# A transformer layer on eight cores: overflow scale, low parts, square sums and one attention tensor changed, and every engine's order rewritten

## The chip, the cores and the metric

The program runs on the 8 cores of one Trainium2 chip, each core on its own two of the 16 sequences, with no traffic between cores. The metric is device time in microseconds of the slowest core; lower is better.

## What is computed

One layer with layer norms behind its two halves, on x of 16 sequences x 256 positions x 256 features. The weights of the second half are quantized inside the kernel: groups of 64 weights share a scale (the mean magnitude, in bf16), and a weight becomes -scale, 0 or +scale.

```python
def attn(x):
    t_out = depthwise_conv3(x) + conv_b
    u, v = x @ Wu.T + bu, x @ Wv.T + bv
    gates = sigmoid(relu(x @ Wg1.T + bg1) @ Wg2.T + bg2)
    return t_out + (cumsum(u * gates, axis=1) * (v * gates)) @ Wu_T
def ffn(x):
    gate, up = split(x @ ternary_quant(w_gate_up).T)
    h = silu(gate) * up
    return (h * rsqrt(mean(h * h) + eps)) @ ternary_quant(w_proj).T
x = layernorm(x + attn(x))
x = layernorm(x + ffn(x))
```

## The kernel before, in words

Each core holds two sequences, b = 0 and 1, with features in the partitions for attention. SyncE (lines 168 to 172) loads x and Wu in two halves, then the gate weights with all small vectors behind them (`rest_in`), then the second sequence and Wv. GpSimd waits until the first half has landed and then issues six loads of 128 x 1024 FFN weights (`load_weights`, line 187), cast to bf16 on the way. Chunks 0 to 3 are gate and up weights, 4 and 5 the projection.

Attention: u, h1, gates and v are fp32 products on TensorE (L695 to L733); VectorE makes the convolution (`conv_middle`, `add_left_tap`, `add_right_tap`), the gated running sum and `times_v`; TensorE adds convolution (`conv_turned`) and `uv_products` in one PSUM bank per half sequence; `stats_y`, `aggregate_y`, `add_eps1` on VectorE, `root1` on GpSimd, `shift_y` on VectorE and `normalize1` on ScalarE make x1, the first layer norm. `turn_x1` turns it on TensorE, `round_x1` on ScalarE takes its fp16 part and `split_x1` (L504, VectorE) subtracts it from the bank for a low part `x1T_lo`.

Quantizing a chunk c: `magnitudes` (ScalarE or VectorE), `group_means` on TensorE, `round_scales` (ScalarE), `floor_scales` (VectorE), then `scale_less_magnitude` on TensorE (spread scales minus magnitudes, two banks of 512), `rest_of` twice on ScalarE, and `mask`, `magnitude`, `keep`, `give_sign` on VectorE, which leave the ternary weights `w_q`.

The overflow scale: h is multiplied by `alpha`, which the RMS norm takes out again, so that it fits fp16. `all_means` (32 small matmuls, L783) and a chain of `top_of_partition`, `turn_top`, `top_of_all`, `spread_top`, `floor_top` find the largest group scale, and `hidden_scale` on GpSimd (L191) raises it to the power -2.

FFN: `gate_up(b, p)` is 16 matmuls on fp16 halves of x1 (L805), for four pairs p; then `silu_gate` (ScalarE), `make_h` (VectorE, waits for `alpha`), `round_h` and `square_h` (ScalarE), `split_h` (VectorE); `down(b, p, t)` is four matmuls (L817). `add_square` sums the four squares of a sequence on VectorE (L526; three additions each), `square_sums` (L828) and `root_rms` make the norm. The tail is `add_ffn`, `stats_z`, `aggregate_z`, `add_eps2`, `root2` (GpSimd), `shift_z`, `normalize2` and the stores. A function `add_square` on GpSimd (DMA with addition) exists already but isn't called, and `GATHERED = (0, 0)`.

The order of every engine is written out by hand as a list of calls; each engine works its list strictly in order, so a call that waits holds back all calls behind it. The eight PSUM banks are given as call arguments; extra `pe.wait_ge` lines between calls guard a bank's reuse.

```python
pool.dma_start(sq[:, b, 0], sq[:, b, p], accum_op=ALU.add).then_inc(sq_gathered[b], 16)
```

Of the kernel before, what the change touches and what calls it, by code (L numbers as in the profile page):

```python
# [8 lines left out]
ALU = mybir.AluOpType  # L9
# [9 lines left out]
P = 128  # L19
# [22 lines left out]
S_WG1, S_WG2, S_SMALL = 0, KD * DH, KD * DH + R  # L42
S_ALL = S_SMALL + C_ALL
TOP_SCALE = 4.0

SCALED = ((0,), (1, 2), (3,), (4, 5))
SET = {c: i for i, cs in enumerate(SCALED) for c in cs}

GATHERED = (0, 0)
# [3 lines left out]
def build_program():  # L53
    nc = bass.Bass("TRN2", target_bir_lowering=False)
    d_xu = nc.dram_tensor("xu", [KD, P, L + R], F32, kind="ExternalInput").ap()
    d_rest = nc.dram_tensor("gate_and_small", [P, S_ALL], F32, kind="ExternalInput").ap()
    d_x1 = nc.dram_tensor("x1", [P, KD, L], F32, kind="ExternalInput").ap()
    d_wv = nc.dram_tensor("wvT", [P, KD, R], F32, kind="ExternalInput").ap()
# [3 lines left out]
    with ExitStack() as ctx:  # L62
# [11 lines left out]
        neg_ident = sb("neg_ident", [P, P], BF16)  # L74
        spread = sb("spread", [P, 4, P], BF16)
        group_mean = sb("group_mean", [P, QUAD], BF16)
        group_heads = sb("group_heads", [P, 2], BF16)
        warm_in = sb("warm_in", [P, P], BF16)
        ones_col = sb("ones_col", [P, 1])
        ones_row = sb("ones_row", [1, P])  # L80
        minus_half, minus_two = sb("minus_half", [P, TT]), sb("minus_two", [P, 1])
        scale_floor = sb("scale_floor", [P, 1])
# [4 lines left out]
        xu = sb("xu_sb", [P, KD, L + R])  # L87
        rest_in = sb("rest_sb", [P, S_ALL])
        wg1T = rest_in[:, S_WG1:S_WG2].rearrange("p (k h) -> p k h", k=KD)
        wg2T = rest_in[:, S_WG2:S_SMALL]  # L90
        small = rest_in[:, S_SMALL:S_ALL]
# [10 lines left out]
        top_col, top_row, top_all = sb("top_col", [P, 1]), sb("top_row", [1, 1]), sb("top_all", [P, 1])  # L102
# [26 lines left out]
        def halves(ap):  # L129
# [4 lines left out]
        xu_in, rest_landed, wv_in, x1_in = sems("xu_in", KD), sem("rest_landed"), sem("wv_in"), sem("x1_in")  # L134
# [27 lines left out]
        CONSTS = 11  # L162
# [22 lines left out]
        def _(pool):  # L185
# [44 lines left out]
            hidden_scale()  # L230
            root_rms(0)
# [7 lines left out]
        def _(act):  # L239
# [16 lines left out]
            def floor_top(bank):  # L256
                act.wait_ge(top_spread, 1)
                nc.scalar.activation(top_all[:], psum[:, bank, 3 * P:3 * P + 1], ACT.Identity,
                                     bias=scale_floor[:]).then_inc(top_floored, 1)
# [40 lines left out]

            def silu_gate(b, p, bank):
# [25 lines left out]
            act.wait_ge(rest_landed, 16)  # L327
# [6 lines left out]
            bias_u(1, 5)  # L334
            tanh_gates(1, 6, 7)
            magnitudes(1)
            round_scales(0, 2)
            magnitudes(3)
            rest_of(0, 0, 6)
            round_scales(1, 2)  # L340
            rest_of(0, 1, 7)
            magnitudes(5)
            round_scales(2, 2)
            rest_of(1, 0, 6)
            rest_of(1, 1, 7)
            rest_of(2, 0, 2)
            rest_of(2, 1, 6)
            normalize1(0, 0, 0)
            rest_of(3, 0, 7)
            normalize1(0, 1, 1)  # L350
            rest_of(3, 1, 2)
            round_scales(3, 6)
            normalize1(1, 0, 4)
            round_x1(0, 0)
            normalize1(1, 1, 5)
            floor_top(3)
            rest_of(5, 0, 7)
            rest_of(5, 1, 1)
            round_x1(1, 2)
            scale_eps()  # L360
            silu_gate(0, 0, 6)
            silu_gate(0, 1, 5)
            rest_of(4, 0, 0)
            rest_of(4, 1, 7)
            round_h(0, 0)
            square_h(0, 0)
# [614 lines left out]
```

## Time and profile before

| what | us |
|---|---|
| median of 3 runs | 64.95 (64.3 to 65.07) |
| the profiled execution's own time | 64.33 |
| span of its slowest core (core 1) | 62.5 |
| spans of all eight cores | 60.8 to 62.5 |
| busy on core 1: PE / DVE / ACT / POOL | 53.1 / 51.9 / 36.2 / 13.1 |

A span runs from a core's first to its last instruction. The profiled execution's own time is 1.8 above its slowest span; this is start and end outside the instructions. All rows below are of that execution, and of core 1 where they name no core.

### The profile page before, as it was taken

The numbers are of one execution on the slowest core, as the hardware profiler recorded it, in microseconds if no ns is written. First come the engines' busy times: TensorE is split into PE (matmuls) and PEld (weight loads), VectorE is DVE, ScalarE is ACT, GpSimd is POOL, SyncE is SP. The second block draws the span as 40 slices with busy tenths as digits, with TensorE's granted clock in tenths as the row PEclk, the third lists the DMA queues.
The fourth block names the chain that finished last, engine by engine and source line by source line (L and its number), as shares of the span: only waits on it lengthen the run. The fifth ranks groups of instructions, "written<-read, shape, count | busy, mean of one in ns | idle before, by whom it ended". The sixth has DMA issues, their size and how long they took to land.

```text
span 62.5 us, 1464 instructions; the slowest of 8 cores (60.8 to 62.5 us)
## 1 busy us (share of the span) xinstructions
PE 53.1 (85%) x400; PEld 40.3 (65%) x400; DVE 51.9 (83%) x129; ACT 36.2 (58%) x72; POOL 13.1 (21%) x22
## 2 busy tenths in 40 slices
PE   0999999999899999991999999999999998992000
PEld 0987667858448566250578968898888986880000
DVE  2550899994999999899979998988999999989620
ACT  3600495855199434998771389299998890200820
POOL 1009980000000050220590000000000024066510
PEclk9999999999999999999558999999999999999985
DMA  0699997999960000000000000000000000000063
GB/s 0 140 266 206 192 157 123 156 153 161 150 118 3 0 0 0 0 5 0 10 0 0 0 0 0 0 0 10 5 0 0 0 0 0 0 0 0 1 232 103
DMA packets 2166, 3.42 MB, mean 55 GB/s; under 512 B 240, under 2 KB 880, under 8 KB 2160
## 3 DMA queue, kind: packets, MB, share of 16 engines
q0 software_dynamic: 864, 1.57, 17.4%
q1 hardware_dynamic: 1296, 1.78, 11.4%
q8 instruction: 3, 0.05, 0.3%
q14 instruction: 3, 0.02, 0.1%
HBM read 4.40 MB, written 0.52 MB: 79 GB/s over the span
## 4 chain that ended last, share of the span: by engine, by line
PE 58%; DMA 18%; issue 8%; DVE 6%; POOL 4%; POOLq 1%; DVEq 0%
PE banks L805 24%; DMA w_bf<-wffn 13%; PE banks L817 11%; PE banks L747 6%; PE banks L773 5%; PE banks L774 5%; DMA xu_sb<-xu 5%; PE banks L828 3%; PE banks L756 1%; PE banks L783 1%; DVE w_keep L423 1%; PE banks L763 1%; POOL spread L223 1%; POOLq L62 1%; DVE w_scale L410 1%
## 5 line engine op out<-in xcount | busy, mean ns | idle before, releaser
L805 PE MATMUL banks<-x1T_hi,w_q 128*128 128x256 f16 x64 | 14.9, 282 | 0.0
L805 PE MATMUL banks<-x1T_lo,w_q 128*128 128x256 f16 x64 | 14.8, 280 | 0.0
L253 ACT ACTIVATE w_rest<-banks 128x512 bf16<-128x512 f32 x12 | 6.9, 596 | 2.3 <-PE banks L774 2.2
L817 PE MATMUL banks<-w_q,hT_hi 128*128 128x256 bf16 x32 | 7.4, 272 | 0.2 <-issue 0.2
L817 PE MATMUL banks<-w_q,hT_lo 128*128 128x256 bf16 x32 | 7.4, 272 | 0.0
L805 PEld LDWEIGHTS banks<-x1T_hi,w_q 128*128 128x128 bf16 x64 | 6.5, 102 | 1.0
L805 PEld LDWEIGHTS banks<-x1T_lo,w_q 128*128 128x128 bf16 x64 | 6.5, 101 | 1.0
L305 ACT ACTIVATE silu<-banks 128x512 f32<-128x512 f32 x8 | 4.8, 596 | 4.1 <-PE banks L805 4.0
L199 POOL TENSOR_TENSOR rms_inv<-rms_base,minus_half 128x2 f32<-128x2 f32 x2 | 2.2, 1076 | 20.7 <-ACT rms_base L319 20.7
L773 PE MATMUL banks<-w_scale,spread 128*128 128x512 bf16 (+1 forms) x12 | 4.8, 401 | 1.6 <-DVE w_scale L410 1.6
L509 DVE SCALAR_TENSOR_TENSOR hT<-banks,alpha,silu 128x512 f32<-128x512 f32 x8 | 5.9, 745 | 0.3 <-ACT silu L305 0.3
L514 DVE TENSOR_TENSOR hT_lo<-hT,hT_hi 128x512 f16<-128x512 f32 x8 | 5.5, 682 | 0.0
L309 ACT ACTIVATE hT_hi<-hT 128x512 f16<-128x512 f32 x8 | 4.9, 630 | 0.4 <-DVE hT L509 0.4
L195 POOL TENSOR_TENSOR rstd<-veps,minus_half 128x2 f32<-128x2 f32 x2 | 1.7, 862 | 16.0 <-DVE veps L495 16.0
L774 PE MATMUL banks<-w_abs,neg_ident 128*128 128x512 bf16 x12 | 5.0, 413 | 0.0
L313 ACT ACTIVATE sq<-hT 128x512 f32<-128x512 f32 x8 | 4.9, 628 | 0.0
L281 ACT ACTIVATE uT<-banks,rest_sb 128x256 f32<-128x256 f32 x4 | 1.7, 471 | 5.5 <-PE banks L695 4.6
L244 ACT ACTIVATE w_abs<-w_bf 128x1024 bf16<-128x1024 bf16 x3 | 3.2, 1057 | 2.8 <-DMA w_bf<-wffn 2.8
L419 DVE TENSOR_TENSOR w_mag<-w_abs,w_rest 128x1024 bf16<-128x1024 bf16 x6 | 4.1, 680 | 0.4 <-ACT w_rest L253 0.2
L187 POOL DMA_DIRECT2D w_bf<-wffn x6 | 3.4, 581 | 4.0 <-DVE restart L573 4.0
L415 DVE TENSOR_TENSOR w_keep<-w_rest,w_abs 128x1024 bf16<-128x1024 bf16 x6 | 4.1, 678 | 0.0
L427 DVE SCALAR_TENSOR_TENSOR w_q<-w_bf,w_keep 128x512 uint32<-128x512 uint32 x6 | 4.1, 677 | 0.0
(102 smaller groups left out, 109.8 us busy)
## 6 DMA issues: line engine op xcount, KB each, us to landing
w_bf<-wffn POOLq DMA_DIRECT2D x6, 256.0 KB, 8.8
xu_sb<-xu SPq DMA_DIRECT2D x2, 256.0 KB, 3.0
out<-out_tok SPq DMA_DIRECT2D x4, 128.0 KB, 2.1
xT_second<-x SPq DMA_DIRECT2D x1, 256.0 KB, 5.0
wvT_sb<-wvT SPq DMA_DIRECT2D x1, 256.0 KB, 5.7
rest_sb<-gate_and_small SPq DMA_DIRECT2D x1, 199.5 KB, 4.1
```

The lines of the kernel that those rows point to most:

```text
L253: nc.scalar.activation(w_rest[:, c, s * BANK:(s + 1) * BANK], psum[:, bank], ACT.Copy).then_inc(w_rest_made[c], 1)
L305: nc.scalar.activation(silu[:, p], psum[:, bank], ACT.Silu).then_inc(silu_made[b], 1)
L309: nc.scalar.activation(hT_hi[:, b, p], halves(hT[:, b, p]), ACT.Copy).then_inc(h_hi[b], 1)
L313: nc.scalar.activation(sq[:, b, p], hT[:, b, p], ACT.Square).then_inc(sq_made[b], 1)
L415: nc.vector.tensor_tensor(w_keep[:, c], w_rest[:, c], w_abs[:, c], ALU.is_lt).then_inc(w_parts_made[c], 1)
L419: nc.vector.tensor_tensor(w_mag[:, c], w_abs[:, c], w_rest[:, c], ALU.add).then_inc(w_parts_made[c], 1)
L509: nc.vector.scalar_tensor_tensor(hT[:, b, p], psum[:, bank], alpha[:, 0:1], silu[:, p], ALU.mult, ALU.mult).then_inc(h_made[b], 1)
L514: nc.vector.tensor_tensor(hT_lo[:, b, p], halves(hT[:, b, p]), hT_hi[:, b, p], ALU.subtract).then_inc(h_lo[b], 1)
L773: nc.tensor.matmul(psum[:, bank], spread[0:rows, j], w_scale[0:rows, SET[c]], start=True, stop=False)
L774: nc.tensor.matmul(psum[:, bank], neg_ident[:], w_abs[:, c, s * BANK:(s + 1) * BANK], start=False, stop=True).then_inc(w_diff_mm[c], 1)
L805: last = nc.tensor.matmul(halves(psum[:, (gate_bank, up_bank)[s]])[:, kk], w[:, kd, s, kk * P:(kk + 1) * P], part[:, b, kd], start=(kd == ...
L817: last = nc.tensor.matmul(psum[:, bank, 0:D], part[:, b, p, kk, t * P:(t + 1) * P], w[:, (p % 2) * 2 + kk], start=(p == 0 and kk == 0 and ...
```

## The change

It does these things:

- Loads: attention's five loads come from one DRAM tensor, each block contiguous; the small vectors move from the gate-weight load to the second x/Wu load, so their readers wait for `xu_in[1]`.
- Overflow scale: the group-scale maximum goes. ScalarE squares the floored scales of the three gate/up sets (`square_scales`), squares them again with a sum along the row (`sum_fourth_powers`), TensorE sums over partitions (`sum_norms`), ScalarE copies (`copy_norm`), and GpSimd takes the power -0.5.
- Low part of x1: TensorE subtracts the rounded part in the bank (`less_rounded_x1`, one 512-column matmul), and ScalarE copies out the rest (`low_x1`). `split_x1` on VectorE goes.
- `scale_less_magnitude` does both banks in one call: two spread matmuls on 32 rows each, placed at different rows of the array, then two with the negative identity, now fp16.
- Squares of sequence 0: products 1 and 2 are added to product 0 by two DMAs with addition, issued by GpSimd, the second waiting for the first; VectorE keeps one addition (p = 3).
- `hold`: 17 matmuls on zeros, whose result nobody reads, ahead of the first `gate_up`.
- All five orders and the banks are new. The FFN takes all four pairs of sequence 0, then those of sequence 1, then the projections; before, the two sequences were mixed. VectorE's `gate_u(1)` stands behind `magnitudes(2)`, ScalarE's `tanh_gates(1)` behind `magnitudes(1)`. Some semaphores are merged.

The diff, cut to its core:

```diff
-GATHERED = (0, 0)
+GATHERED = (3, 0)
...
+    widths = [L + R, L + R + C_ALL, KD * DH + R, KD * L, KD * R]
+    d_attn = nc.dram_tensor("attention", [P * sum(widths)], F32, kind="ExternalInput").ap()
...
+            sp.dma_start(xu_and_small[:, 0:L + R], d_xu0).then_inc(xu_in[0], 16)
+            sp.dma_start(xu_and_small[:, L + R:], d_xu1).then_inc(xu_in[1], 16)
+            sp.dma_start(wg[:], d_wg).then_inc(wg_in, 16)
...
             def hidden_scale():
-                pool.wait_ge(top_floored, 1)
-                nc.gpsimd.tensor_tensor(alpha[:], top_all[:], minus_two[:], ALU.pow).then_inc(alpha_ready, 1)
+                pool.wait_ge(norm_copied, 1)
+                nc.gpsimd.tensor_tensor(alpha[:], norm_all[:], minus_half[:, 0:1], ALU.pow).then_inc(alpha_ready, 1)
...
             hidden_scale()
+            add_square(0, 1)
+            add_square(0, 2)
             root_rms(0)
...
+                nc.scalar.activation(scale_sq[0:rows], w_scale[0:rows, i], ACT.Square).then_inc(scales_squared[i], 1)
...
+                nc.scalar.activation(scale_sq[0:rows], scale_sq[0:rows], ACT.Square,
+                                     accum_out=norm_cols[0:rows, i:i + 1]).then_inc(norm_made[i], 1)
...
+                nc.scalar.activation(x1T_lo[:, b], halves(psum[:, bank]), ACT.Copy).then_inc(x1_lo[b], 1)
...
+                nc.tensor.matmul(psum[:, bank], neg_ident[:], x1T_hi[:, b].rearrange("p k t -> p (k t)"), start=False,
+                                 stop=True, skip_group_check=True).then_inc(x1_rest[b], 1)
...
+                for s in range(2):
+                    j = 2 * SCALED[SET[c]].index(c) + s
+                    rows = slice(j * QUAD, (j + 1) * QUAD)
+                    nc.tensor.matmul(psum[:, (first, second)[s]], spread[rows, j], w_scale[rows, SET[c]], start=True,
+                                     stop=False, tile_position=(j * QUAD, 0))
+                for s in range(2):
+                    nc.tensor.matmul(psum[:, (first, second)[s]], neg_ident[:], w_abs[:, c, s * BANK:(s + 1) * BANK],
+                                     start=False, stop=True).then_inc(w_diff_mm[c], 1)
```

The new orders around the FFN's start. ScalarE, from the last magnitudes:

```python
magnitudes(5); round_scales(2, 7); rest_of(1, 0, 3); normalize1(0, 0, 5); rest_of(1, 1, 2)
round_scales(3, 4); normalize1(0, 1, 6); rest_of(2, 0, 7); rest_of(3, 0, 5); rest_of(2, 1, 3)
rest_of(3, 1, 2); round_x1(0, 7); square_scales(2); normalize1(1, 0, 0); low_x1(0, 7)
sum_fourth_powers(2); normalize1(1, 1, 1); rest_of(5, 0, 5); rest_of(4, 0, 4); rest_of(5, 1, 3)
silu_gate(0, 0, 2); copy_norm(7); round_x1(1, 1); rest_of(4, 1, 6); scale_eps(); silu_gate(0, 1, 5)
```

TensorE, from v of the second sequence (waits on banks left out):

```python
v_products(1, 3); uv_products(0, 0, 5); scale_less_magnitude(0, 4, 2); uv_products(0, 1, 6)
group_means(3, 7); group_means(4, 4); uv_products(1, 0, 0); scale_less_magnitude(1, 3, 2)
uv_products(1, 1, 1); group_means(5, 4); scale_less_magnitude(2, 7, 3)
scale_less_magnitude(3, 5, 2); scale_less_magnitude(4, 4, 6); turn_x1(0, 7)
scale_less_magnitude(5, 5, 3); less_rounded_x1(0, 7); hold(17, 2); gate_up(0, 0, 2, 0)
sum_norms(7); turn_x1(1, 1); gate_up(0, 1, 5, 4); less_rounded_x1(1, 1); gate_up(0, 2, 3, 2)
gate_up(0, 3, 7, 6); gate_up(1, 0, 5, 0); gate_up(1, 1, 1, 4); gate_up(1, 2, 3, 2); gate_up(1, 3, 7, 6)
```

VectorE, from the magnitudes of chunk 2 to the first `make_h`, and around the square that waits for the DMAs:

```python
magnitudes(2); gate_u(1); times_v(0, 0, 7); floor_scales(0); times_v(0, 1, 7); running_sum(1)
...
mask(5); magnitude(5); make_h(0, 0, 0); mask(4); make_h(0, 1, 4); keep(5); split_h(0, 0)
...
split_h(0, 3); make_h(1, 1, 4); add_square(0, 3); make_h(1, 2, 2); add_square(1, 1); make_h(1, 3, 6)
add_square(1, 2); split_h(1, 0); add_square(1, 3); split_h(1, 1); add_ffn(0, 0, 5); split_h(1, 2)
stats_z(0, 0); split_h(1, 3)
```

## Rows read from the trace of the kernel before

**Rows 1.** Span and granted clock of three of the eight cores.

```profile
core 1: 62.5 us, clock 0.957
...
core 3: 60.8 us, clock 0.989
...
core 7: 61.8 us, clock 0.978
```

**Rows 2.** Busy time by stretch, core 1: engines in the order PE, PEld, DVE, ACT, POOL.

```profile
28.00:32.00 4.00, 2.65 (x12) 1.58 (x11) 4.00 (x9) 3.21 (x7) 1.67 (x1) 0.73 0.02 4
...
32.00:36.00 4.00, 4.00 (x33) 3.35 (x32) 3.54 (x7) 1.40 (x3) 0.66 (x1) 0.84 0.00 0
```

**Rows 3.** The chain that ended last, in order of time: start, length, what.

```profile
36.98 8.73 PE banks L805 x80
...
59.67 0.41 DVE out_tok L554
```

**Rows 4.** Timeline of TensorE: start, us, work, idle before.

```profile
20.29 0.38 PE L773 MATMUL banks<-w_scale,spread 128*128 128x512 bf16 x1
...
20.50 0.38 PE L774 MATMUL banks<-w_abs,neg_ident 128*128 128x512 bf16 x1
...
21.14 1.99 PE L747 MATMUL banks<-xu_sb,goT 128*128 128x256 f32 x8
...
25.16 0.39 PE L773 MATMUL banks<-w_scale,spread 64*128 64x512 bf16 x1
...
25.48 0.39 PE L774 MATMUL banks<-w_abs,neg_ident 128*128 128x512 bf16 x1
...
29.49 0.38 PE L773 MATMUL banks<-w_scale,spread 128*128 128x512 bf16 x1 [1.34 <-DVE w_scale L410]
...
31.70 0.42 PE L805 MATMUL banks<-x1T_hi,w_q 128*128 128x256 f16 x1
...
56.27 0.27 PE L817 MATMUL banks<-w_q,hT_lo 128*128 128x256 bf16 x1
```

**Rows 5.** Timeline of VectorE.

```profile
6.15 0.44 DVE L575 TENSOR_SCALAR bg_half<-rest_sb 128x2 f32<-128x2 f32 x1 [1.88 <-DMA rest_sb<-gate_and_small]
...
15.41 0.43 DVE L404 TENSOR_SCALAR w_abs<-w_bf 128x1024 uint16<-128x1024 uint16 x1 [0.87 <-DMA w_bf<-wffn]
...
34.51 1.29 DVE L423 TENSOR_TENSOR w_keep<-w_mag,w_keep 128x1024 bf16<-128x1024 bf16 x2
...
32.70 0.69 DVE L504 TENSOR_TENSOR x1T_lo<-banks,x1T_hi 128x512 f16<-128x512 f32 x1 [0.46 <-ACT x1T_hi L299]
...
36.32 0.74 DVE L509 SCALAR_TENSOR_TENSOR hT<-banks,alpha,silu 128x512 f32<-128x512 f32 x1
...
57.14 0.47 DVE L531 SCALAR_TENSOR_TENSOR z<-banks,rms_inv,x_tok 128x256 f32<-128x256 f32 x1
```

**Rows 6.** Timeline of ScalarE.

```profile
13.30 1.06 ACT L244 ACTIVATE w_abs<-w_bf 128x1024 bf16<-128x1024 bf16 x1 [0.63 <-DMA w_bf<-wffn]
...
36.71 1.08 ACT L253 ACTIVATE w_rest<-banks 128x512 bf16<-128x512 f32 x2
...
41.64 1.14 ACT L313 ACTIVATE sq<-hT 128x512 f32<-128x512 f32 x2
```

**Rows 7.** Timeline of GpSimd.

```profile
22.52 1.03 POOL L195 TENSOR_TENSOR rstd<-veps,minus_half 128x2 f32<-128x2 f32 x1 [13.32 <-DVE veps L495]
...
30.33 2.33 POOL L191 TENSOR_TENSOR alpha<-top_all,minus_two 128x1 f32<-128x1 f32 x1 [3.43 <-ACT top_all L258]
...
59.02 0.54 POOL L210 TENSOR_TENSOR rstd<-veps,minus_half 128x1 f32<-128x1 f32 x1 [0.39 <-DVE veps L544]
```

**Rows 8.** DMA: issues by tile, microseconds to landing; last, the six weight loads.

```profile
xu_sb<-xu SPq DMA_DIRECT2D x2, 256.0 KB, 3.0
...
out<-out_tok SPq DMA_DIRECT2D x4, 128.0 KB, 2.1
...
DMA to landing us min/median/max: 5.5/8.8/10.7
```

More of the change, by code:

```diff
@@ L346, in _ @@
[L346 to L350, printed above, removed]
-            rest_of(3, 1, 2)
[L352 to L359, printed above, removed]
+            square_scales(0)
+            sum_fourth_powers(0)
+            square_scales(1)
@@ new lines, in _ @@
+            rest_of(0, 0, 4)
+            sum_fourth_powers(1)
+            rest_of(0, 1, 2)
+            magnitudes(5)
+            round_scales(2, 7)
+            rest_of(1, 0, 3)
+            normalize1(0, 0, 5)
+            rest_of(1, 1, 2)
+            round_scales(3, 4)
+            normalize1(0, 1, 6)
+            rest_of(2, 0, 7)
+            rest_of(3, 0, 5)
+            rest_of(2, 1, 3)
+            rest_of(3, 1, 2)
+            round_x1(0, 7)
+            square_scales(2)
+            normalize1(1, 0, 0)
@@ L360, in _ @@
+            low_x1(0, 7)
+            sum_fourth_powers(2)
+            normalize1(1, 1, 1)
+            rest_of(5, 0, 5)
+            rest_of(4, 0, 4)
+            rest_of(5, 1, 3)
+            silu_gate(0, 0, 2)
+            copy_norm(7)
+            round_x1(1, 1)
+            rest_of(4, 1, 6)
             scale_eps()
-            silu_gate(0, 0, 6)
             silu_gate(0, 1, 5)
-            rest_of(4, 0, 0)
-            rest_of(4, 1, 7)
+            low_x1(1, 1)
+            square_h(0, 0)
@@ L387, in _ @@
-            square_h(1, 3)
-            rms_under_root(1, 6)
+            rms_under_root(1, 4)
             normalize2(0, 0)
@@ L585, in _ @@
             add_left_tap(1)
+            add_right_tap(1)
             gate_u(0)
@@ L657, in _ @@
-            split_h(0, 2)
-            add_square(1, 2)
-            split_h(0, 3)
+            split_h(0, 2)
+            make_h(1, 0, 0)
+            split_h(0, 3)
+            make_h(1, 1, 4)
+            add_square(0, 3)
+            make_h(1, 2, 2)
+            add_square(1, 1)
+            make_h(1, 3, 6)
+            add_square(1, 2)
+            split_h(1, 0)
             add_square(1, 3)
             split_h(1, 1)
-            add_ffn(0, 0, 4)
+            add_ffn(0, 0, 5)
             split_h(1, 2)
-            add_ffn(0, 1, 7)
+            stats_z(0, 0)
@@ L687, in warm_up, with hold @@
             def warm_up(n, bank):
+                for _ in range(n):
+                    nc.tensor.matmul(psum[:, bank, 0:P], warm_in[:], warm_in[:], start=True, stop=True)
+            def hold(n, bank):
                 for _ in range(n):
@@ L766, in group_means, with scale_less_magnitude @@
                 last.then_inc(mean_mm[SET[c]], 1)
-            def scale_less_magnitude(c, s, bank):
+            def scale_less_magnitude(c, first, second):
                 pe.wait_ge(scale_floored[SET[c]], 1)
                 pe.wait_ge(consts_pool, 3)
-                rows = 2 * QUAD * len(SCALED[SET[c]])
-                j = 2 * SCALED[SET[c]].index(c) + s
-                nc.tensor.matmul(psum[:, bank], spread[0:rows, j], w_scale[0:rows, SET[c]], start=True, stop=False)
-                nc.tensor.matmul(psum[:, bank], neg_ident[:], w_abs[:, c, s * BANK:(s + 1) * BANK], start=False,
-                                 stop=True).then_inc(w_diff_mm[c], 1)
@@ new lines, in scale_less_magnitude, with sum_norms @@
+                for s in range(2):
+                    nc.tensor.matmul(psum[:, (first, second)[s]], neg_ident[:], w_abs[:, c, s * BANK:(s + 1) * BANK],
+                                     start=False, stop=True).then_inc(w_diff_mm[c], 1)
+            def sum_norms(bank):
+                for i in range(NORMED):
+                    pe.wait_ge(norm_made[i], 1)
+                for i in range(NORMED):
+                    last = nc.tensor.matmul(psum[:, bank, 0:1], ones_all[:], norm_cols[:, i:i + 1], start=(i == 0),
+                                            stop=(i == NORMED - 1))
+                last.then_inc(norm_mm, 1)
```

421 lines of the change are left out of this document (189 added, 232 removed).

## The prediction

> **What bounds the kernel now.** I read first the cores, then the stretches, the chain, and last the engines' timelines. The slowest core has a span of 62.5, others end at 60.8 and 61.8 [rows 1]. Core 1 differs from them in a stretch of low TensorE clock: granted 0.73 and 0.84 between 28 and 36 [rows 2], right after TensorE stood idle for 1.34 waiting for a floored scale [rows 4]. With that the first FFN matmuls last 0.42 instead of 0.27, half rate. The chain then runs through TensorE without a gap: 80 matmuls in 8.73, that is 0.109 each [rows 3], up to the last one at 56.27 [rows 4]; then comes a chain of short VectorE and GpSimd steps to the last write at 59.67 [rows 3], with 2.83 left for the store. So three pieces set the end: when the FFN starts (31.70), TensorE's FFN work, and the tail of 62.5 - 56.4 = 6.1. VectorE has hardly a gap ahead of the FFN either; it reaches the first `make_h` at 36.32 [rows 5].
>
> **Ahead of the FFN: VectorE.** The small vectors now come with the second load, so the convolution, that waited for the gate weights until 6.15 [rows 5], starts some 1.4 earlier (a load lands 3.0 after issue [rows 8]). That gain ends at 15.41: there VectorE waits for chunk 2 in either order, since GpSimd's weight loads are unchanged. But work is moved behind that wait. `gate_u(1)` needs `tanh_gates(1)`, now behind `magnitudes(1)`, which waits for its load until 13.30 and lasts 1.06 [rows 6]; the gates are ready at 15.0, and `gate_u(1)` (0.60) falls behind 15.41, where before it was done.
>
> From 15.41 to the first `make_h` before: 36.32 - 15.41 = 20.9. A 128x512 step takes 0.61 of VectorE's time when the next follows at once (two in 1.29, the last 0.68 long [rows 5]). Gone: two `split_x1` 1.2, the two maxima about 0.3, idle of 0.46 ahead of `split_x1` [rows 5] and 0.2 ahead of a maximum; moved behind: `keep(5)` 0.6. Added: `gate_u(1)` 0.6. That is 20.9 - 1.2 - 0.3 - 0.7 - 0.6 + 0.6 = 18.7, so 34.1; waits for `uv_products` add 0.4: VectorE reaches `make_h(0, 0)` at 34.5, 1.8 earlier.
>
> **Ahead of the FFN: TensorE and ScalarE.** Chunk 2's magnitudes exist at 15.84, its means at 16.2, v of the second sequence is done at 18.05 (1.9 as two product calls in 1.99 [rows 4]). Then until the first `gate_up`: four `uv_products` at 0.95 = 3.8; three `group_means` at 0.32 = 1.0; six chunks of `scale_less_magnitude`. A 512-column matmul starts 0.21 before the next where the shape stays (20.29 to 20.50) and 0.32 where it is 64 rows after 128 (25.16 to 25.48) [rows 4]. The two spread matmuls of 32 rows were never run here: from below, side by side, 0.32 for both, from above 0.54; the other two take 0.32 + 0.21. So 0.85 to 1.07 a chunk; I take 0.96, six are 5.8. Then `turn_x1(0)` 0.6, `less_rounded_x1` 0.3 (both by columns from the rows above), `hold` 17 x 0.056 = 0.95 (half the columns of the 0.109 matmul). Sum 12.45, so 30.5.
>
> The Trainium skill, TensorEngine Tiling (Array Packing), Key Properties, says that changing the tiling mode drains the engine. Rows 4 agree as far as 0.32 against 0.21 goes. By the rule alone, with its tiles in parallel, a chunk costs the lower 0.85, and the sum falls by 0.7.
>
> ScalarE gets six squares (0.51 each, by two `square_h` in 1.14), two `low_x1` (0.48, by two `rest_of` in 1.08 [rows 6]), a small copy, and loses one small copy: +4.2 in all. Most of the squares lie in gaps before 21, but `magnitudes(5)` is pushed to 21.6. From there ScalarE is nearly full: `magnitudes(5)` to 22.6, then sixteen steps of 0.45 to 0.5 with 0.4 of waiting for differences put `round_x1(0)` at 28.2, `normalize1(1, 0)` at 29.3 and `low_x1(0)` done at 30.2. `hold` waits for that `normalize1`, starts at 29.85 and ends at 30.85. **FFN starts at 30.85**, against 31.70, and at the full clock: TensorE's longest idle stretch there is then 0.5 instead of 1.34.
>
> **alpha.** After `gate_up(0, 0)` (16 x 0.109 = 1.75, to 32.6) `sum_norms` takes 0.35, `copy_norm` comes behind the first `silu` at 33.3, GpSimd follows. Its power took 2.33 with exponent -2, 0.54 on one column with -0.5 [rows 7]. The exponent is now -0.5, so I take 0.55 (upper bound 2.33): alpha at 34.3, just ahead of VectorE's 34.5. The old path (32 matmuls, two maxima, two turns) goes from TensorE and VectorE: on TensorE some 1.5, paid into the items above.
>
> **The FFN.** TensorE: 8 x 16 + 64 = 192 matmuls x 0.109 = 21.0; two `square_sums` 1.6; `turn_x1(1)` 0.6; the second `less_rounded_x1` 0.3; `sum_norms` 0.35: 23.85. Chunk 4's differences (0.86) are now ahead of it. All pairs of sequence 0 come first; I followed the waits: `make_h(0, 1)` ends at 36.8, needed at 40.8; `silu(1, 3)` at 46.6 frees its bank behind one `down`. So no wait ends last on TensorE, and it is done at 30.85 + 23.85 = 54.7. VectorE from 34.5: eight `make_h` 5.3, six weight steps 3.7, eight `split_h` 4.9, four additions (two fewer) 2.4, 0.75 for `add_ffn` and `stats_z`: 51.95 with 0.4 of waits for ScalarE. TensorE needs its last `split_h` at 52.9: 0.95 of slack.
>
> **The DMA additions** cost VectorE nothing while they land in time. `square_h(0, 1)` is ready at 38.55, `square_h(0, 2)` at 40.1; `add_square(0, 3)` is due at 45.1, behind it stand `make_h(1, 2)`, further additions and all splits of sequence 1. Each DMA moves 256 KB within SBUF: from below 3.0 (a load of that size), from above 5.5 (GpSimd's first cast load [rows 8]). I take 3.5, near the load of the same size with some time for GpSimd's issuing: ready at 38.65 + 7.0 = 45.65, 0.55 late, inside the slack.
>
> **The tail.** Before, from the start of `add_ffn(1, 1)` at 57.14 [rows 5], 0.9 after TensorE's last matmul started, to the last write 2.53. Now VectorE has caught up: `add_ffn(1, 1)` at 54.9, the write at 57.45, the end 2.83 later: 60.3 on core 1, 2.2 less. **Which core is slowest:** core 1 lost about 1.4 to the half rate (eight matmuls 0.85, the differences and `turn_x1` ahead of them 0.55), so without it it would have ended at 61.1, and core 7, whose loads land later, at 61.8 is 0.7 behind. So the slowest is at 60.3 + 0.7 = 61.0. Outside the span lie 64.33 - 62.5 = 1.83: 62.8 in terms of the profiled execution, 2.4% below its 64.33. That execution is 0.6 below the median 64.95; carrying half of that, **63.1**.
>
> **One DRAM tensor** I put at nothing: sizes, rows and issuing order of the loads stay, GpSimd's loads hide all but the first. Bounds: the ends of cores with no low clock lie within 1.0 of each other [rows 1], mostly by landings, so -1.0 to +1.0.
>
> **The rivals.** (a) *The additions come late, and the kernel gets slower.* At 5.5 each the sum is ready at 49.65, VectorE stands 4.55 in front of `add_square(0, 3)`, less the slack 3.6 reach TensorE, which waits for sequence 1's low parts: 62.8 + 3.6 = 66.4. It decides from 4.4 a piece, where the gain of 1.5 is gone. For it: they are issued in software and two stand in series; against: no other transfer runs then. 0.15. (b) *The FFN starts no earlier.* With spread matmuls one behind the other and slightly longer squares with sums, 1.3 comes on top of a ScalarE chain with no gap: start at 32.1, 64.1. For it: sixteen ScalarE steps in a row; against: 0.96 is already the middle. 0.16. (c) *The clock falls in spite of `hold`*, as on core 1: 1.4 more, 64.2. For it: `turn_x1` and the low part wait for each other; against: 0.5 of idling. 0.10. (d) *The power stays at 2.33*: `make_h` 1.8 later, less the slack 0.85 at the end: 63.7. 0.04.
>
> **How the numbers follow.** My forecast has 0.55. A measurement of this kernel tells about 2% (1.3 us) from no change. Of the forecast's 0.55 some 0.45 is faster by more, as 63.1 is 2.8% below the median with 0.5 to spare; with 0.05 from a DRAM gain within the others faster is 0.50. (b), (c), (d) and the forecast's upper part make 0.35 within 2%; (a) and a bad sum of several, 0.15 slower. The range reaches from 61.8 (DRAM gain and lower bounds of the chunks) to 65.6 (additions at about 5).
>
> **What would show it.** Right: a first `gate_up` near 31 at 0.109 a matmul with a clock of 1.0; `make_h(0, 0)` near 34.5; the power at 0.55; `add_square(0, 3)` starting within 1 of its forerunner's end; TensorE's last matmul near 54.7 and 5.6 behind it. Wrong: VectorE idle for over 2 on the DMA; `gate_up` starting after 32; a granted clock under 0.9 between 28 and 36; x1's low part released by ScalarE later than 31; a tail over 6.

## The result: 65.12 against 64.72, and the profile after

Over 20 runs each, the changed kernel takes 65.12 us (64.66 to 66.93) and the kernel before 64.72 (63.88 to 67.05); the ratio is 1.007 with a 95% interval of 1.005 to 1.010. The forecast was 63.1. So the change is slower by 0.7%, a small amount that its interval sets apart from nothing, and the 2.4% that it was to win is missing. The profiled execution took 65.02, with spans from 61.9 to 63.4. Where an experiment below has no ratio, too few of its runs were undisturbed: on the chip of e9 to e12 the second die's TensorE ran at a granted clock of 0.81 from about 42 to 50 in each of their four profiles (the kernel before has a mean clock of 0.92 on that die against 0.97 on the first), and those kernels are read from the first die and from their traces. The experiments ran on four chips (e1 to e4, e5 to e8, e9 to e12, e13 to e15), each group beside the kernel before; a ratio is to that, while spans and counts of cores are compared across chips.

Spans and granted clock of three cores after the change [before: rows 1]:

```profile
core 0: 61.9 us, clock 0.992
...
core 2: 63.4 us, clock 0.963
...
core 6: 62.1 us, clock 0.948
```

Timeline of TensorE on core 2, the slowest: start, us, work, idle before it in brackets [before: rows 4].

```profile
25.36 0.39 PE L795 MATMUL banks<-w_scale,spread 32*128 32x512 bf16 x2
25.69 0.60 PE L798 MATMUL banks<-w_abs,neg_ident 128*128 128x512 bf16 x2
26.22 0.39 PE L795 MATMUL banks<-w_scale,spread 32*128 32x512 bf16 x2
...
29.39 1.11 PE L701 MATMUL banks<-warm_in 128*128 128x128 bf16 x17 [0.59 <-ACT x_tok L311]
30.34 0.27 PE L817 MATMUL banks<-x1T_hi,w_q 128*128 128x256 f16 x1
...
32.08 0.73 PE L805 MATMUL banks<-norm_cols,ones_all 128*128 128x1 f32 x6
...
45.91 0.27 PE L829 MATMUL banks<-w_q,hT_lo 128*128 128x256 bf16 x1
...
47.76 1.16 PE L840 MATMUL banks<-ones_col,sq_sum 128*128 128x1 f32 x8 [1.57 <-DVE sq_sum L542]
...
48.95 0.42 PE L829 MATMUL banks<-w_q,hT_lo 128*128 128x256 bf16 x1
49.16 0.42 PE L829 MATMUL banks<-w_q,hT_hi 128*128 128x256 bf16 x1
...
51.93 0.27 PE L829 MATMUL banks<-w_q,hT_lo 128*128 128x256 bf16 x1
...
57.54 0.27 PE L829 MATMUL banks<-w_q,hT_lo 128*128 128x256 bf16 x1
```

The FFN starts at 30.34, at full rate, 1.36 earlier than before and half a microsecond earlier than forecast. Then, at 46.2, TensorE stands idle for 1.57 in front of `square_sums(0, 1)` (L840). Behind that a matmul lasts 0.42 instead of 0.27 and the next starts 0.21 later instead of 0.11: from 48.95 to 51.93 there are fourteen at half rate, (0.213 - 0.109) x 14 = 1.5 us. The last matmul starts at 57.54; less 1.57 and 1.5 it would be 54.5, near the forecast's 54.7.

The stretches say the same; the last number but two is the granted clock [before: rows 2, where the low stretch lay between 28 and 36].

```profile
36.00:46.00 10.00, 10.00 (x94) 8.88 (x91) 9.14 (x15) 8.68 (x17) 1.79 (x2) 1.00 0.31 53
46.00:48.00 2.00, 0.43 (x5) 0.28 (x3) 1.08 (x2) 0.61 (x2) 0.00 (x0) 1.00 0.02 3
48.00:51.00 3.00, 3.00 (x18) 2.38 (x19) 3.00 (x6) 2.63 (x7) 0.74 (x1) 0.58 0.01 3
51.00:54.00 3.00, 3.00 (x26) 2.56 (x24) 2.63 (x6) 0.37 (x1) 0.00 (x0) 0.85 0.00 0
```

The clock is 1.00 through the FFN and the wait, and falls behind it (0.58, 0.85). Core 0 had the same wait, 1.63, kept the clock, and ended at 61.9. In this execution the clock of six of eight cores fell, behind waits of 1.26 to 1.63; that of cores 0 and 5 did not, with 1.63 and 1.68. The end of a core depends on its start too: core 6 lost the clock and ended at 62.1, as its FFN started at 29.71, and core 5 kept the clock and ended at 62.8, as its FFN started at 30.96. In the 20 runs 84 core spans have a mean clock of 0.975 or more and average 61.6, 76 have less and average 63.2. So the fall costs a core about 1.6 and strikes about half of them, and the slowest of eight had it in 19 of 20 runs. The mean over a span is a rough count: in e8 below the clock falls only after the last matmul, where it costs nothing, and still takes the mean of some cores under 0.975.

What TensorE waited for: the timeline of VectorE on core 2 [before: rows 5].

```profile
35.08 0.75 DVE L525 SCALAR_TENSOR_TENSOR hT<-banks,alpha,silu 128x512 f32<-128x512 f32 x1 [0.52 <-POOL alpha L193]
...
44.40 0.74 DVE L525 SCALAR_TENSOR_TENSOR hT<-banks,alpha,silu 128x512 f32<-128x512 f32 x1
46.91 0.69 DVE L542 TENSOR_TENSOR sq_sum<-sq 128x512 f32<-128x512 f32 x1 [1.77 <-DMA sq<-sq]
```

The timeline of GpSimd [before: rows 7]; L208 issues the additions.

```profile
33.22 1.75 POOL L193 TENSOR_TENSOR alpha<-norm_all,minus_half 128x1 f32<-128x1 f32 x1 [5.59 <-ACT norm_all L275]
38.84 0.92 POOL L208 DMA_DIRECT2D sq<-sq  x1 [3.87 <-ACT sq L334]
42.77 0.87 POOL L208 DMA_DIRECT2D sq<-sq  x1 [3.01 <-DMA sq<-sq]
49.96 0.74 POOL L201 TENSOR_TENSOR rms_inv<-rms_base,minus_half 128x2 f32<-128x2 f32 x1 [6.33 <-ACT rms_base L340]
```

And a part of the chain that ended last (start, length, what) [before: rows 3].

```profile
37.64 0.65 ACT sq L334
38.28 0.02 issue
...
38.84 3.37 DMA sq<-sq
...
42.77 4.05 DMA sq<-sq
```

VectorE is idle for 1.77 before `add_square(0, 3)` (L542), released by the second DMA addition. Both additions stand on the chain. The second square was ready at 38.28; 0.56 later GpSimd's first issue starts, 3.37 after that the sum has landed; 0.56 more to the second issue and 4.05 to its landing: 38.28 + 0.56 + 3.37 + 0.56 + 4.05 = 46.82, against VectorE at 45.14. `alpha` took 1.75 and `make_h(0, 0)` waited 0.52 for it.

### The profile page after: what moved, and what is told of

The parts are those of the page before. It is cut to its first block, busy times and chain, and to the rows that moved or that the text cites. A ratio compares the mean times of both kernels' runs of the same rounds, so it can differ in the third digit from the quotient of the medians.

```text
span 63.4 us, 1436 instructions; the slowest of 8 cores (61.9 to 63.4 us)
## 1 busy us (share of the span) xinstructions
PE 52.1 (82%) x389; PEld 39.7 (63%) x389; DVE 50.1 (79%) x119; ACT 40.5 (64%) x83; POOL 14.0 (22%) x24
## 4 chain that ended last, share of the span: by engine, by line
PE 47%; DMA 17%; DVE 10%; issue 9%; ACT 5%; POOL 3%; POOLq 1%; SPq 1%; DVEq 0%; ACTq 0%
PE banks L829 13%; DMA sq<-sq 12%; PE banks L715 9%; DMA xu_sb<-attention 6%; PE banks L760 6%; PE banks L798 3%; PE banks L840 3%; PE banks L817 3%; POOL alpha L193 3%; PE banks L783 2%; PE banks L746 2%; PE banks L795 2%; PE banks L701 2%; PE banks L754 2%; ACT w_rest L257 2%
## 5 line engine op out<-in xcount | busy, mean ns | idle before, releaser
L817 PE MATMUL banks<-x1T_hi,w_q 128*128 128x256 f16 x64 | 14.1, 273 | 0.0
L817 PE MATMUL banks<-x1T_lo,w_q 128*128 128x256 f16 x64 | 14.1, 272 | 0.0
L829 PE MATMUL banks<-w_q,hT_hi 128*128 128x256 bf16 x32 | 8.6, 307 | 0.0
L829 PE MATMUL banks<-w_q,hT_lo 128*128 128x256 bf16 x32 | 8.6, 305 | 0.0
L298 ACT ACTIVATE uT<-banks,xu_sb 128x256 f32<-128x256 f32 x4 | 1.7, 470 | 5.0 <-PE banks L707 3.9
L829 PEld LDWEIGHTS banks<-w_q,hT_hi 128*128 128x128 f16 x32 | 3.8, 118 | 0.7
L760 PE MATMUL banks<-xu_sb,goT 128*128 128x256 f32 x16 | 4.2, 386 | 0.0
L345 ACT ACTIVATE out_tok<-z,shift,rstd 128x256 f32<-128x256 f32 x3 | 1.8, 599 | 3.7 <-DVE shift L565 3.6
L452 DVE TENSOR_TENSOR w_keep<-w_mag,w_keep 128x1024 bf16<-128x1024 bf16 x6 | 4.0, 683 | 0.1
```

The source lines that it names most:

```text
L760: last = nc.tensor.matmul(psum[:, bank, 0:D], goT[:, b, k, t * P:(t + 1) * P], wuT[:, k], start=False, stop=(k == KR - 1), skip_group_chec ...
L817: last = nc.tensor.matmul(halves(psum[:, (gate_bank, up_bank)[s]])[:, kk], w[:, kd, s, kk * P:(kk + 1) * P], part[:, b, kd], start=(kd == ...
L829: last = nc.tensor.matmul(psum[:, bank, 0:D], part[:, b, p, kk, t * P:(t + 1) * P], w[:, (p % 2) * 2 + kk], start=(p == 0 and kk == 0 and ...
```

## The experiments

The theory after this reading: (T1) the two DMA additions in series are late by about 1.6 at TensorE; (T2) that wait lowers the clock on about half of the cores and costs another 1.5. The rivals: the wait is only moved work, since VectorE is full; the FFN's new order, the hold or the single DRAM tensor costs something of its own.

### e1: all three additions on VectorE

```diff
-GATHERED = (3, 0)
+GATHERED = (0, 0)
-            add_square(0, 1)      # GpSimd
-            add_square(0, 2)
             split_h(0, 1)         # VectorE
+            add_square(0, 1)
...
             make_h(1, 0, 0)
+            add_square(0, 2)
```

> The changed kernel with sequence 0's three square additions back on VectorE and no DMA additions. Theory A (the additions land late, TensorE stands in front of the first square sum, and its clock falls behind that idle time): TensorE's idle time there goes from 1.6 us to under 0.3, the granted clock stays 1.0 from 46 to 56, the last FFN matmul comes near 55 instead of 57.5, time near 63.2, ratio to the kernel before 0.975. Theory B (VectorE is the bound, and 1.2 us of additions come back on it): the last matmul stays at 57 or later, ratio 1.00 or above.

Measured 64.25, ratio 0.988 (0.983 to 0.993), between the two theories. The clock stays: it is 1.00 from 28 to 58 on all eight cores of the profile, and 7 of 80 core spans have a mean below 0.975, against 76 of 160; those 7 are as long as the others, 62.1. TensorE still waits twice, and the first `root_rms` power takes 2.54 where it took 0.74 after the change. TensorE's timeline on core 7, then GpSimd's:

```profile
48.61 1.02 PE L840 MATMUL banks<-ones_col,sq_sum 128*128 128x1 f32 x8 [0.90 <-DVE sq_sum L540]
...
54.85 0.27 PE L829 MATMUL banks<-w_q,hT_hi 128*128 128x256 bf16 x1 [0.90 <-DVE hT_lo L528]
```

```profile
50.81 2.54 POOL L201 TENSOR_TENSOR rms_inv<-rms_base,minus_half 128x2 f32<-128x2 f32 x1 [14.32 <-ACT rms_base L338]
```

So a part of the wait is VectorE's own work (two more steps of 0.6), as the rival said; behind two waits of 0.90, 6.2 apart, in place of one of 1.57, the clock stays at 2.4 GHz.

### e2 and e3: the wait moved behind three more projections

e2 moves one call on TensorE; e3 also moves one on VectorE.

```diff
-            square_sums(0, 1)
             pe.wait_ge(h_made[1], 1)
             down(0, 0, 1, 0)
             down(0, 1, 0, 5)
             down(0, 2, 0, 5)
             down(0, 3, 0, 5)
+            square_sums(0, 1)
# e3 also, on VectorE
-            add_square(0, 3)
             make_h(1, 2, 2)
             add_square(1, 1)
+            add_square(0, 3)
```

> The changed kernel with both DMA additions, only the first square sum of TensorE moved behind four more projection calls. Theory A: TensorE works through the time in which the additions land, but VectorE stays held back in front of its addition for 1.8 us, so its last low part is late and TensorE waits up to 1 us for it; clock 1.0 on most cores; ratio 0.985. Theory B (VectorE's wait, not TensorE's, costs all the time): ratio 1.005, as the changed kernel.

> As the run with the later square sum, and VectorE's waiting addition stands behind two more calls too. Theory A: nobody waits for the DMA, VectorE's 1.2 us of additions are really saved, ratio 0.975 or a little below the run with all additions on VectorE. If the DMAs cost time in themselves (slower neighbours while they move 512 KB), it stays above that run by 0.005 or more.

Measured 66.08 and 65.16, neither with a ratio. In e2 TensorE's wait moved to where VectorE's delay next reached it, 1.31 in front of sequence 1's low part, and 19 of 32 core spans had a low clock; in the profiled execution, the shortest, one of eight cores fell. In e3 the waits are 0.29, 0.55 and 0.22 on core 2, 6 of 32 are low, and its shortest run took 63.88 with a slowest span of 62.3. That agrees with T1, but it is one run. And e3's profile has a case that T2 does not explain: core 0 had waits of the same length as core 2, 0.29, 0.55 and 0.22, and fell to 0.50 from 54 on.

```profile
core 0: 63.9 us, clock 0.949
...
core 2: 62.1 us, clock 0.991
```

### e4 and e9: the wait filled with unread matmuls

```diff
             pe.wait_ge(silu_made[1], 2)
+            hold(24, 1)            # e4: 24 matmuls 128x128 on zeros
+            # e9 instead: 7 matmuls 128x512 on magnitudes, unread
             square_sums(0, 1)
```

> The changed kernel with 24 matmuls on zeros (1.35 us at the full clock, results unread) in front of the first square sum, nothing else. The wait for the DMA stays. If half of the loss is the clock that falls behind the idle time, the granted clock from 48 to 54 goes from 0.58 to 0.85 up to 1.0 and the time falls by 1.3 us, ratio 0.987. If only the wait counts, ratio 1.005 as the changed kernel.

> The changed kernel with its wait for the DMA filled by 7 matmuls of 512 columns (7 x 0.216 = 1.5 us, results unread) in place of the 24 small ones of the fourth run. Clock theory: granted clock 1.0 from 46 to 56 on all cores, slowest span 62.0 to 62.5 instead of 63.5, and, with few instructions added, 1.6 us outside the span as elsewhere: 63.9, ratio 0.985. If only the wait counts: slowest span 63.4 and ratio 1.005.

e4 took 64.98, ratio 0.998 (0.993 to 1.004), so in device time the forecast gain did not come. VectorE still waited for the DMA, but the mean clock was below 0.975 on only 10 of 80 core spans, and the slowest span has a median of 62.5 against 63.55: one microsecond, as T2 asks. Yet in eight of ten runs 2.0 to 3.0 lay outside the spans, against 1.5 to 1.7 in the kernel before on that chip, and took the gain back; e7 below adds as many matmuls and shows no such thing. Why is open. The stretch behind the wait, e4 on core 3:

```profile
49.00:55.00 6.00, 5.93 (x56) 5.19 (x56) 5.78 (x13) 3.27 (x9) 1.91 (x3) 1.00 0.00 0
```

e9 gave 65.0 and no ratio. In its profile the first die had a clock of 1.0 from 28 to 58, and in its nine runs the slowest core of that die ended at 61.6 to 62.2, with a median of 62.0. In the six runs of e10, which has the wait unfilled on the same chip, that median is 63.1: here too filling the wait is worth about one microsecond, and 1.5 to 1.9 lay outside the spans.

### e5: all additions on VectorE, and the sums two projections later

```diff
             pe.wait_ge(silu_made[1], 2)
-            square_sums(0, 1)
             pe.wait_ge(h_made[1], 1)
...
             down(0, 2, 0, 5)
+            square_sums(0, 1)
             down(0, 3, 0, 5)
```

This stands on e1's edits.

> All additions on VectorE as in the first run, and the first square sum of TensorE behind three more projection calls. Theory A: the 0.9 us that TensorE still waited in front of it go too, the last matmul comes 0.5 to 0.9 earlier than in the first run (56.4 on most cores), ratio 0.978. If VectorE's low parts are then late instead, TensorE's wait only moves to the projections of sequence 1 and the ratio stays at 0.988.

A miss: 65.3, ratio 1.001 (0.995 to 1.007), slower than e1. TensorE's two waits moved together, and the clock fell behind them on six of eight cores. TensorE's timeline on core 2, and its stretches:

```profile
50.47 0.27 PE L829 MATMUL banks<-w_q,hT_hi 128*128 128x256 bf16 x1 [0.70 <-DVE hT_lo L528]
...
53.49 0.27 PE L829 MATMUL banks<-w_q,hT_hi 128*128 128x256 bf16 x1 [1.04 <-DVE hT_lo L528]
```

```profile
46.00:52.00 6.00, 5.29 (x50) 4.58 (x48) 5.42 (x9) 4.48 (x10) 2.54 (x1) 1.00 0.01 1
52.00:55.00 3.00, 1.96 (x13) 1.32 (x12) 2.26 (x6) 0.41 (x2) 1.42 (x2) 0.79 0.00 0
55.00:58.00 3.00, 3.00 (x20) 2.29 (x19) 1.98 (x7) 0.35 (x1) 0.21 (x1) 0.64 0.00 0
```

Waits of 0.70 and 1.04, 3.0 apart, did what e1's 0.90 and 0.90, 6.2 apart, did not: 47 of 80 core spans have a low clock. The edit removed no work and hardly any waiting (1.74 in sum against 1.80). It brought two waits nearer to each other and the clock fell; the ratio is 1.3% higher than e1's, on another chip. That the distance between the waits decides is the nearest reading, not shown.

### e6: e1 without the hold

```diff
-            hold(17, 2)
```

> The first run (additions on VectorE) without the 17 matmuls on zeros ahead of the FFN. If they keep the clock up, cores fall to half rate between 29 and 34 as in the kernel before, and the time rises by 0.5 to 1.4 us (ratio 0.995 to 1.01). If the shorter idle stretch alone kept it up, the FFN starts 0.5 earlier and the ratio is 0.98.

Measured 64.14, ratio 0.978 (0.969 to 0.986), so not slower than e1. TensorE idles for 1.18 in front of the first `gate_up`, the clock stays at 1.0 from 28 to 46 on all cores, and the FFN starts 0.7 earlier on the mean than in e1 (29.9 against 30.6). But `alpha`'s power takes 2.06 here, not 1.74, so on core 0 VectorE's first `make_h` comes only 0.5 earlier (34.88 against 35.38). TensorE's wait at `square_sums(0, 1)` is 1.27, not 0.90, behind it the clock of two of eight cores fell, and 13 of 32 core spans have a low mean clock. The hold is not what costs the changed kernel its gain. TensorE's timeline on core 1:

```profile
30.69 0.27 PE L817 MATMUL banks<-x1T_hi,w_q 128*128 128x256 f16 x1 [1.18 <-ACT x1T_lo L318]
```

### e7: the kernel before, its own wait filled

```diff
             pe.wait_ge(w_rest_made[3], 1)
+            warm_up(24, 7)
             scale_less_magnitude(5, 0, 7)
```

> The kernel before with 24 matmuls on zeros in the 1.34 us in which TensorE waits for the last floored scales ahead of the FFN. If its slowest cores owe their length to the fallen clock, the granted clock from 28 to 36 stays 1.0, the slowest core comes down from 63.5 to 62.3 and the ratio is 0.98. If the clock is not it, 1.00.

Measured 63.74, ratio 0.972 (0.966 to 0.979). The kernel before had the same idle stretch on all eight cores and a low clock behind it on three, 0.73 and 0.84 on core 1 [rows 2]. Here all eight cores show 1.00 in both stretches; core 2:

```profile
28.00:32.00 4.00, 3.93 (x42) 2.91 (x42) 4.00 (x9) 3.82 (x9) 0.57 (x2) 1.00 0.02 4
32.00:36.00 4.00, 3.95 (x37) 3.51 (x37) 4.00 (x8) 1.90 (x6) 2.05 (x1) 1.00 0.00 0
```

24 matmuls that nobody reads, in a wait that was there anyway, are worth as much as the whole change was forecast to bring. The kernel before had one half-rate stretch on its slowest core, at 32; the changed kernel took it away there and has one of about the same price at 49.

### e8, e14, e13: one DMA addition

In e8 the second DMA addition becomes a VectorE step behind `make_h(1, 0)`, and `square_sums(0, 1)` goes behind three projections. e14 is the same kernel on another chip; e13, run beside e14, has the first edit alone.

```diff
-GATHERED = (3, 0)
+GATHERED = (2, 0)
             add_square(0, 1)
-            add_square(0, 2)                                # GpSimd
...
-                    dve.wait_ge(sq_added[b], p - 1)
+                    dve.wait_ge(sq_added[b], p - max(GATHERED[b], 1))
             make_h(1, 0, 0)
+            add_square(0, 2)                                # VectorE
# e8 and e14 also, on TensorE
-            square_sums(0, 1)
             pe.wait_ge(h_made[1], 1)
...
             down(0, 2, 0, 5)
+            square_sums(0, 1)
```

> One DMA addition instead of two, one addition back on VectorE, the first square sum behind three more projection calls. One DMA is landed 3.9 us behind its square (at 42.2), ahead of VectorE's next need at 44: no wait on it. VectorE saves 0.6 us against the run with three additions; if that run is bound by VectorE, this one is 0.3 to 0.6 us faster (ratio 0.972), if by TensorE the same (0.978).

> Against the changed kernel only the second DMA addition is replaced by one on VectorE; TensorE's list, with square_sums(0, 1) behind down(0, 0, 0), is untouched. Theory (the second addition is what cost the gain): VectorE ends add_square(0, 3) near 46.2, TensorE, there at 46.0, waits under 0.4 and keeps 2.4 GHz; 0.4 above the kernel that also moved the sums, ratio near 0.962 to the kernel before. Rival (moving the sums gave half of the earlier gain): a TensorE wait over 0.8 in front of square_sums and a ratio of 0.975 or more.

> The kernel with one DMA addition and the sums three projections later, the same code as e8, once more. If its 0.956 was a property of the kernel and not of that chip's hour, the ratio lies between 0.948 and 0.965 again, and the first root_rms power takes 1.03 to 1.04 as there.

| kernel | us | ratio to before | slowest span, median |
|---|---|---|---|
| e8 | 62.64 | 0.956 (0.948 to 0.963) | 61.1 |
| e14, the same | 63.03 | 0.953 (0.940 to 0.966) | 61.45 |
| e13, sums not moved | 63.19 | 0.957 (0.939 to 0.974) | 61.65 |

Each of the three has four runs.

Cores of e8; then VectorE's timeline in e8 on core 7; then TensorE's in e13 on core 2:

```profile
core 0: 60.4 us, clock 0.982
...
core 2: 60.0 us, clock 0.978
...
core 7: 60.9 us, clock 0.970
```

```profile
43.71 0.68 DVE L541 TENSOR_TENSOR sq_sum<-sq 128x512 f32<-128x512 f32 x1
...
45.57 0.68 DVE L541 TENSOR_TENSOR sq_sum<-sq_sum,sq 128x512 f32<-128x512 f32 x1
```

```profile
46.70 1.02 PE L840 MATMUL banks<-ones_col,sq_sum 128*128 128x1 f32 x8 [0.30 <-DVE sq_sum L541]
...
52.97 0.27 PE L829 MATMUL banks<-w_q,hT_hi 128*128 128x256 bf16 x1 [0.92 <-DVE hT_lo L529]
```

This is the fastest version, ahead of both kernels. In e8 `add_square(0, 3)` follows at 45.57 without a wait, where the changed kernel stood for 1.77; TensorE's longest wait in the FFN is 0.22, its clock is 1.00 up to 56 on every core, and its last matmul starts at 54.5 on core 2, as forecast. With the first edit alone (e13) TensorE waits 0.30 at the sums and 0.92 at a low part, behind a `root_rms` power of 2.54, and the result is the same within its interval. As e13 differs from the changed kernel in the second addition alone, the second DMA addition was the loss: its slowest span is 61.65 against 63.55. The moved sums are worth 0.2 in the medians and 0.5 in the mean of all core spans (60.8 in e14 against 61.3), which the intervals of the ratios don't tell from nothing.

### e12: e8 without the hold

```diff
-            hold(17, 2)
```

> The run with one DMA addition, without the 17 matmuls on zeros ahead of the FFN. They were 0.3 us longer than the wait that they cover: without them, and if the clock stays up, ratio 0.951; if the clock falls at the FFN's start on some cores, 0.97 or more.

Median 64.41 on the chip of e9, where the kernel before took 66.72; no ratio. On the first die the FFN starts at about 29.9, but the first `root_rms` power lasts 2.54, not 1.04; VectorE waits 0.75 for it and TensorE 1.06 at 52.80 (core 0). So the earlier start brought nothing that this run can show.

### e10: five DRAM tensors again

```diff
-    d_attn = nc.dram_tensor("attention", [P * sum(widths)], F32, kind="ExternalInput").ap()
...
+    d_xu0, d_xu1, d_wg, d_x1, d_wv = (nc.dram_tensor(f"attention{i}", [P, w], F32, kind="ExternalInput").ap()
+                                      for i, w in enumerate(widths))
```

> The changed kernel with the same five loads read from five DRAM tensors. I put the one tensor at nothing: ratio 1.007 as the changed kernel, each load's issue-to-landing within 0.5 us of it. If the one tensor slowed the loads, the FFN starts earlier here and the ratio falls to 0.995 or less; if it sped them up, 1.015 or more.

Median 65.2, the slowest span 63.65 against 63.55 after the change; from issue to landing the median of each load over the eight cores lies within 0.5 of its time with one tensor, some earlier, some later (single cores differ by up to 1.6), and the FFN starts at 29.8 to 30.8 against 29.7 to 31.0. One tensor or five: no difference was seen, and nothing finer than about 0.5 could be seen on that chip.

### e11 and e15: the long powers on GpSimd

e11 repeats `alpha`'s power right behind it, then on ones, then with exponent -2; all three are unread. e15 is e1 with one unread power where the DMA addition stood.

```diff
             hidden_scale()
+            pool.wait_ge(norm_copied, 1)     # e11
+            nc.gpsimd.tensor_tensor(probe_out[:, 0:1], norm_all[:], minus_half[:, 0:1], ALU.pow)
+            nc.gpsimd.tensor_tensor(probe_out[:, 1:2], ones_col[:], minus_half[:, 0:1], ALU.pow)
+            nc.gpsimd.tensor_tensor(probe_out[:, 2:3], norm_all[:], minus_two[:], ALU.pow)
...
+            pool.wait_ge(sq_made[0], 2)      # e15
+            nc.gpsimd.tensor_tensor(probe_out[:], ones_col[:], minus_half[:, 0:1], ALU.pow)
             root_rms(0)
```

> The changed kernel with three more powers on GpSimd behind alpha: the same again, ones to the power -0.5, and the same values to the power -2; all one column, results unread. If the 1.75 us of alpha is a price of its values, the repeat takes 1.75 again and ones 0.55; if it is a price of coming first after a long idle time or beside a busy VectorE, the repeat falls to 0.55; if the exponent -2 costs more, the third takes 2.3.

> The kernel with all additions on VectorE, and GpSimd given one unread one-column power when the second square is made, where the DMA addition stood. If it is GpSimd's long idle stretch (14.3) that makes the first root_rms power last 2.54, the probe takes the long time and root_rms falls to 0.55 to 1.05, VectorE's wait of 0.73 goes, and the ratio is 0.975 to 0.985. If the length belongs to the instruction's place or its two columns, root_rms stays at 2.54 and the ratio near 0.988.

GpSimd's timeline in e11 on core 3, and in e15 on core 0:

```profile
33.01 1.73 POOL L194 TENSOR_TENSOR alpha<-norm_all,minus_half 128x1 f32<-128x1 f32 x1 [5.61 <-ACT norm_all L283]
34.71 0.55 POOL L198 TENSOR_TENSOR probe_out<-norm_all,minus_half 128x1 f32<-128x1 f32 x1
35.23 0.53 POOL L199 TENSOR_TENSOR probe_out<-ones_col,minus_half 128x1 f32<-128x1 f32 x1
35.73 0.88 POOL L200 TENSOR_TENSOR probe_out<-norm_all,minus_two 128x1 f32<-128x1 f32 x1
```

```profile
37.63 0.55 POOL L198 TENSOR_TENSOR probe_out<-ones_col,minus_half 128x1 f32<-128x1 f32 x1 [3.46 <-ACT sq L338]
48.49 2.53 POOL L206 TENSOR_TENSOR rms_inv<-rms_base,minus_half 128x2 f32<-128x2 f32 x1 [10.31 <-ACT rms_base L344]
```

The same power on the same values takes 1.73 first and 0.55 right behind: neither values nor exponent make `alpha` long (exponent -2 adds 0.33). In e15 the probe takes 0.55 after 3.5 of idling, and `root_rms` behind it still 2.53: of the two cases expected, the one in which the probe shortens it did not happen. Its ratio, 0.973 (0.961 to 0.985), can't be told from e1's.

## Why the prediction was wrong

- **FFN's start: right.** Forecast 30.85 at full clock, measured 30.34. Six `scale_less_magnitude` take 0.86 each instead of 0.96, the lower bound: the two 32-row spread matmuls run side by side, 0.33 for both (25.36 to 25.69 in the timeline of TensorE above). By the rule of the Trainium skill that the prediction named, with tiles in parallel, a chunk costs 0.85: the trace agrees with 0.86. `hold` took 0.95, as forecast.

- **The clock at the FFN's start: right.** Rival (c) did not happen: 1.0 on every core. I had put the half rate of before at 1.4, and e7 shows about that: the median of its slowest spans is 62.2 against 63.5 in the kernel before, 1.3 less; by the ratio of 0.972 the time is 1.8 less.

- **alpha: mis-sized.** 1.75 instead of 0.55; rival (d) had 2.33. The 0.54 had been read from the last power of the tail [rows 7]; e11 shows 0.55 for a repeated power and 1.73 for this one, ahead of it. It came at 34.97 instead of 34.3, as the power also started 0.5 earlier than forecast, and VectorE waited 0.52 for it. `sum_norms` took 0.59 instead of 0.35.

- **The DMA additions: the step that failed.** It said "I take 3.5", "ready at 38.65 + 7.0 = 45.65, 0.55 late, inside the slack". Measured from the square to the landing are 8.54, not 7.0: 3.37 and 4.05 from issue to landing, and 0.56 twice from a semaphore to the next issue. So the two transfers are 0.4 of the miss and the two hand-overs 1.1. The sum was ready 1.68 after VectorE. The 0.56 was not in the sum at all: the price of a transfer from its issue had been taken for the price of a link in a chain. The Trainium skill, DMA: Bandwidth & Descriptors, Anatomy of one DMA — SWDGE (gpsimd) path, has a fit of 2.0 + bytes / 436,000 us for one DMA that GpSimd issues; as an estimate that is 2.6 for 256 KB. Both additions here took more (3.37 and 4.05), and the measurement decides.

- **The slack: taken at the wrong place.** The 0.95 was VectorE's lead over the last `split_h` of sequence 1. But `square_sums(0, 1)` stands in TensorE's list behind the first `down`, and in front of all others; there VectorE's idle 1.77 gave TensorE an idle 1.57, so the slack was 0.20. Nearly all that the sum was late reached TensorE at once. The prediction's sign for this case, VectorE idle for over 2, did not appear: 1.77 was enough.

- **What was left out: the clock behind the wait.** Rival (a) was the right mechanism, with a chance of 0.15 and a price for the idle time alone, and a point of decision of 4.4 a piece. The pieces were 3.93 and 4.61 with the issue, 4.27 on the mean, below that point, and the gain was gone all the same: 1.57 of waiting and 1.5 of half rate behind it. The prediction read this pattern in the kernel before (1.34 idle, then 0.73) and priced it at 1.4 there, and it asked for it at the FFN's start (rival (c)), but not behind the wait that rival (a) describes: there the half rate was put at nothing. That 65.12 lies inside the stated range of 61.8 to 65.6 is luck: the upper end was meant for additions of about 5 each, without a fall of the clock.

- **The tail and the DRAM tensor: right.** 63.4 - 57.54 = 5.86 against 5.6; e10 against nothing. The path from the last matmul is as forecast.

Without the second addition the rest of the change does what was forecast: the slowest span is 61.1 in e8 and 61.65 in e13, against the forecast of 61.0. The ratios of 0.956 and 0.957 are better than the forecast of 0.976 because the kernel before was slower on those chips (65.15 and 65.65, with slowest spans of 63.5 and 64.0) than in the execution that the forecast starts from (64.33 and 62.5).

## What to carry to other kernels

Price a wait by what it does to TensorE twice: its own length, and the half rate that may follow; here a wait of 1.6 cost 3.1 on half of the cores, and a kernel on eight cores pays for the unluckiest. Take slack at the first reader in each engine's written order, not at the last one, and count a chain of DMAs from semaphore to landing. If a wait can't be removed, fill it with unread matmuls and time the result (it gave 2.8% in e7, nothing in e4), and look at the granted clock of the stretch behind it; e1 against e5 suggests keeping two waits apart.

## What was unexpected in the hardware

- **Idle time and the clock.** Behind one idle stretch of 1.6 the granted clock fell to half rate on about half of the cores and stayed at 1.0 on the others, in the same execution and at the same place of the program. 1.18 of idling ahead of the FFN (e6) and two of 0.90 (e1) were not followed by a fall; 0.70 and 1.04 close together (e5) were, on six of eight cores, 1.27 at the sums in e6 on two, and 0.29, 0.55 and 0.22 in e3 on one. So no length of a wait divides the cases here.
- **The first `root_rms` power.** The same instruction on two columns takes 2.54 in e1, e5, e6, e13 and e15, 1.19 before the change, 1.04 in e8 and e14, 0.74 after the change, and is nearly the same on all eight cores of a kernel (but in e12 2.54 on one die and 0.72 on the other, in e9 0.74 on one and 0.72 to 1.05 on the other). It isn't idle time: 16.9 of idling stand before the 1.19, 9.2 before the 1.04 and 8.9 before a 2.54. It isn't cured by a power ahead of it (e15). The cause stays open. VectorE waits 0.7 for it where it is long, which may be a part of why the versions with all additions on VectorE gained less; e13 has the long one too and is only 0.2 slower than e14.
- **A third clock.** On one chip the second die's TensorE ran at 0.81 from about 42 to 50 (to 51 in e12) in each of the four kernels profiled there, beside the two levels of 1.0 and 0.5 that the other stretches are made of.
